# A graph layer's long loops written out, with its update products, node loads and one-hots rearranged

## The diff under test

- The loops over blocks are gone: each engine's program is written out with constant block numbers, and waits compare with constants.
- SyncE sends the list of columns right after the edges, ahead of the store and the loads of the node tiles. The store goes out one block later, and the node loads are three blocks behind the edge block in place of two.
- The edge products use three PSUM banks in turn (ZRING) in place of four. The fourth (bank 3, PRODUCTS) takes the products of every node update; before, they went into the segment bank that had just been copied. TensorE makes them after the second group of the next block in place of the end of the same block.
- The one-hot of a block, one tensor_tensor over 16 tiles (128x768), becomes sixteen tensor_scalar instructions of 128x48 with one scalar per partition, four of them ahead of each group.
- VectorE's steps of the node update have one semaphore each for the second, third and fourth part, hid has two buffers, the third step moves from the third group to the second, the second step from the first group to the third of a block, and the fourth from the first to the last.

```diff
-QUAD = 4
 SUM_LAG = 2
+ZRING = 3
+PRODUCTS = 3
...
-        STEPS = 11
-        X_READ = 9
-        QUADS = (NB - 2 - LISTED) // QUAD
+        SECOND = 5
+        THIRD = 4
+        FOURTH = 2
         UPDATES = NB - LAG + 1
+        LAST_COLUMNS = NB - 2
...
+        def tiles_gathered(b, s):
+            tiles = tiles_with_edges(GROUPS * b + s)
+            return min(tiles, GROUP - COLUMN_TILES[b % 2]) if b >= LISTED and s == GROUPS - 1 else tiles
+        def has_columns(b):
+            return LISTED <= b <= LAST_COLUMNS
+        def column_blocks(b):
+            return (b - LISTED) // 2 + 1
...
-            def fetch(i, half, stores=True, loads_again=True, lists=True):
-                b = block_of(i, half)
+            def fetch(b):
                 sp.wait_ge(z_ready, GROUPS * (b - 2) + GROUPS)
-                sp.dma_start(edge_buf[:, half, :], edgesT[bass.ds(b, 1), :, :].rearrange("a p n -> p (a n)"))\
-                  .then_inc(edges_in[half], 16)
-                if stores:
-                    sp.wait_ge(upd_step, STEPS * (b - 4))
-                    node_store(sp, b - 5, 1 - half, out_stored[1 - half])
-                if loads_again:
-                    sp.wait_ge(upd_step, STEPS * (b - 4) + X_READ)
-                node_load(sp, b - 2, half, node_in[half])
-                if lists:
-                    blocks_copied = i + half - LISTED // 2
-                    sp.wait_ge(dve_columns[1 - half], DVE_PARTS[1 - half] * blocks_copied + 1)
-                    sp.wait_ge(act_columns[1 - half], ACT_PARTS[1 - half] * blocks_copied + 1)
-                    column_list(b + 1, 1 - half)
-            fetch(1, 0, stores=False, loads_again=False, lists=False)
-            fetch(1, 1, stores=False, loads_again=False, lists=False)
-            fetch(2, 0, stores=False, lists=False)
+                sp.dma_start(edge_buf[:, b % 2, :], edgesT[b, :, :]).then_inc(edges_in[b % 2], 16)
+                if b >= LISTED and has_columns(b + 1):
+                    if has_columns(b - 1):
+                        sp.wait_ge(dve_columns[(b - 1) % 2], DVE_PARTS[(b - 1) % 2] * column_blocks(b - 1))
+                        sp.wait_ge(act_columns[(b - 1) % 2], ACT_PARTS[(b - 1) % 2] * column_blocks(b - 1))
+                    column_list(b + 1, (b + 1) % 2)
+                if b >= 6:
+                    sp.wait_ge(fourth_step, FOURTH * (b - 5))
+                    node_store(sp, b - 6, b % 2, out_stored[b % 2])
+                if b >= 3:
+                    load_node(b - 3)
+            def load_node(t):
+                if t >= 2:
+                    sp.wait_ge(third_step, THIRD * (t - 1))
+                node_load(sp, t, t % 2, node_in[t % 2])
+            for b in range(2, LISTED - 1):
+                fetch(b)
             sp.wait_ge(columns_made, 1)
             sp.dma_start(columns_dram, column_i[0:NB, :]).then_inc(columns_out, 16)
             sp.wait_ge(columns_out, 16)
             column_list(LISTED, 0)
-            fetch(2, 1, lists=False)
-            with sp.Fori(0, QUADS) as k:
-                for q in range(QUAD):
-                    fetch(LISTED // 2 + 2 * k + q // 2, q % 2)
-            fetch(NB // 2 - 1, 0)
-            fetch(NB // 2 - 1, 1, lists=False)
+            for b in range(LISTED - 1, NB):
+                fetch(b)
...
-            def copy_segment(i, half, bank):
-                n = block_of(i, half) - LAG
-                act.wait_ge(sums_ready, GROUPS * (n + 1) + GROUPS)
-                if not (isinstance(n, int) and n == 0):
-                    act.wait_ge(roll_done, n)
-                act.activation(seg_sums[:, half, :, :].rearrange("p a n -> p (a n)"), banks[:, bank, 0:2 * SEG], ACT.Copy)\
-                   .then_inc(seg_copied, 1)
-            def relu(i, half, updates=True, roots=True, ahead=False, listed=False, bank=None):
-                b = block_of(i, half)
-                slot = 1 - half
+            def copy_segment(t):
+                act.wait_ge(sums_ready, GROUPS * (t + 1) + GROUPS)
+                if t > 0:
+                    act.wait_ge(roll_done, t)
+                act.activation(seg_sums[:, t % 2, :, :].rearrange("p a n -> p (a n)"), banks[:, seg_bank(t), 0:2 * SEG],
+                               ACT.Copy).then_inc(seg_copied, 1)
+            def relu(b):
+                slot = (b + 1) % 2
                 at = ACT_FIRST[slot]
+                ahead = has_columns(b + 1)
                 if ahead:
                     values = load_columns(slot, at, ACT_CHUNKS[slot][0][0])
                 for s in range(GROUPS):
@@ -477,16 +485,18 @@
                             at += chunks[k]
                         if k == 0:
-                            if s == GROUPS - 1 and listed:
-                                act.wait_ge(columns_in[half], 16 * (i + 2 - LISTED // 2))
-                            act.wait_ge(added[GROUPS * half + s], i + 1)
+                            if s == GROUPS - 1 and has_columns(b + 2):
+                                act.wait_ge(columns_in[b % 2], 16 * column_blocks(b + 2))
+                            act.wait_ge(added[GROUPS * (b % 2) + s], b // 2 + 1)
                             act.activation(msg[:, s, :], msg[:, s, :], ACT.Relu).then_inc(relu_done, 1)
                         if ahead and k < len(following):
                             values = load_columns(slot, at, following[k])
-                    if s == 2 and updates:
-                        copy_segment(i, half, bank)
-                    if s in (1, 3) and roots:
-                        square_root(b - LAG - 1, s // 2)
+                    if s == 2 and b >= LAG:
+                        copy_segment(b - LAG)
+                    if s == 2 and b >= LAG + 2:
+                        square_root(b - LAG - 2, 1)
+                    if s == 3 and b >= LAG + 1:
+                        square_root(b - LAG - 1, 0)
...
-            relu(0, 1, updates=False, roots=False)
-            relu(1, 0, roots=False, bank=seg_bank(0))
-            relu(1, 1, bank=seg_bank(1))
-            relu(2, 0, listed=True, bank=seg_bank(2))
-            for half in range(2):
-                act.nop().then_inc(act_columns[half], 1)
-            relu(2, 1, ahead=True, listed=True, bank=seg_bank(3))
-            with act.Fori(0, QUADS) as k:
-                for q in range(QUAD):
-                    relu(LISTED // 2 + 2 * k + q // 2, q % 2, ahead=True, listed=True, bank=seg_bank(LISTED + q - LAG))
-            relu(NB // 2 - 1, 0, bank=seg_bank(NB - 2 - LAG))
-            relu(NB // 2 - 1, 1, bank=seg_bank(NB - 1 - LAG))
-            square_root(UPDATES - 2, 0)
+            for b in range(1, NB):
+                relu(b)
...
-            def update_tile(n, half, bank, landed_at):
-                pe.wait_ge(node_in[half], landed_at)
-                update(n, products_of(bank), lambda _: xT_buf[:, half, :],
-                       lambda _: seg_sums[:, half, 0, 0:NT], lambda _: seg_sums[:, half, 1, 0:NT])
+            def update_tile(t):
+                pe.wait_ge(node_in[t % 2], 32 * (t // 2 + 1))
+                if t == 0:
+                    pe.wait_ge(consts_in, 16 * 4)
+                else:
+                    pe.wait_ge(second_step, SECOND * t)
+                update(t, products_of(PRODUCTS), lambda _: xT_buf[:, t % 2, :],
+                       lambda _: seg_sums[:, t % 2, 0, 0:NT], lambda _: seg_sums[:, t % 2, 1, 0:NT])
...
+            def run_block(b):
+                half = b % 2
+                early = b < EARLY_BLOCKS
                 block_places = load_places(GROUPS * b - SUM_LAG, GROUPS)
                 for s in range(GROUPS):
                     group = GROUPS * b + s
                     if s == 0:
-                        pe.wait_ge(edges_in[half], 16 * (i + 1))
-                    pe.wait_ge(added[GROUPS * (1 - half) + s], i + half)
+                        pe.wait_ge(edges_in[half], 16 * (b // 2 + 1))
+                    pe.wait_ge(added[(group - ZRING) % RING], (group - ZRING) // RING + 1)
                     if early:
                         pe.wait_ge(turned_back, group + 1)
-                    if turned and s == GROUPS - 1:
-                        pe.wait_ge(dve_columns[half], DVE_PARTS[half] * (i - LISTED // 2 + 1) + 1)
-                        pe.wait_ge(act_columns[half], ACT_PARTS[half] * (i - LISTED // 2 + 1) + 1)
-                    edge_products(s, edge_buf[:, half, :], early=group if early else None,
-                                  turned=turned_x[:, half, :] if turned else None, column_tiles=COLUMN_TILES[half]).then_inc(z_ready, 1)
+                    turned = None
+                    if has_columns(b) and s == GROUPS - 1:
+                        pe.wait_ge(dve_columns[half], DVE_PARTS[half] * column_blocks(b))
+                        pe.wait_ge(act_columns[half], ACT_PARTS[half] * column_blocks(b))
+                        turned = turned_x[:, half, :]
```

(215 more changed lines are left out.)

103 lines of the change are left out of this document (40 added, 63 removed).

## The computation

```python
def layer(x, edge_index, edge_attr, W_msg, b_msg, W_upd, b_upd, gamma, beta):
    src, dst = (edge_index[0], edge_index[1])
    n = x.shape[0]                                           # 12500 nodes, 128 features
    msg_in = jnp.concatenate([x[src], edge_attr], axis=-1)   # 212500 x 256
    msg = jax.nn.relu(msg_in @ W_msg + b_msg)
    summed = jax.ops.segment_sum(msg, dst, num_segments=n)
    counts = jax.ops.segment_sum(jnp.ones((msg.shape[0],), x.dtype), dst, num_segments=n)
    mean_msg = summed / jnp.maximum(counts, 1.0)[:, None]
    h = jnp.concatenate([x, mean_msg], axis=-1) @ W_upd + b_upd
    mu = jnp.mean(h, axis=-1, keepdims=True)
    var = jnp.mean(jnp.square(h - mu), axis=-1, keepdims=True)
    h = (h - mu) * jax.lax.rsqrt(var + 1e-05) * gamma + beta
    return jax.nn.relu(h + x)
# output: layernorm(x + layer(...)), without scale and shift
```

## The kernel as it stood

| | |
|---|---|
| time, median of 3 | 2003.32 us (1994.57 to 2006.13) |
| the profiled execution | 1992.91 us, span 1990.8 us |
| TensorE, matmuls | 1525.1 us busy, 77% |
| TensorE, weight loads | 1455.0 us busy, 73% |
| VectorE | 1417.5 us busy, 71% |
| ScalarE | 1376.6 us busy, 69% |
| GpSimd | 1472.4 us busy, 74% |
| mean granted clock of TensorE | 0.664 |

### Profiler output for the unedited kernel

How to read it: one execution, slowest core, us unless ns; L and a number is a source line. 1 busy time by engine, 2 the same in 40 slices (tenths; PEclk the granted TensorE clock), 3 DMA queues, 4 the chain that set the end, 5 groups by cost and what they waited for, 6 DMA issues and landing times. The chain is left out here.

```text
span 1990.8 us, 51237 instructions
## 1 busy us (share of the span) xinstructions
PE 1525.1 (77%) x9590; PEld 1455.0 (73%) x9591; DVE 1417.5 (71%) x10523; ACT 1376.6 (69%) x11251; POOL 1472.4 (74%) x1526
## 2 busy tenths in 40 slices
PE   6978778778778778778767878778768767678776
PEld 5977677777777767768767878767767767677776
DVE  4477767767767767767767767777767777777775
ACT  0267777777777777777777777777777777777772
POOL 7677777777777777777777777777777777777770
PEclk7976666666666666665667565666766767766666
DMA  9744334343343343343343343343343443433430
GB/s 289 239 141 127 104 127 126 104 126 126 106 126 120 110 127 110 120 126 107 123 126 120 110 127 103 126 127 105 126 126 103 127 126 104 126 119 108 126 118 28
DMA packets 126055, 247.19 MB, mean 124 GB/s; under 512 B 45273, under 2 KB 84500, under 8 KB 112324
## 3 DMA queue, kind: packets, MB, share of 16 engines
q1 hardware_dynamic: 75339, 141.70, 21.6%
q0 software_dynamic: 48480, 99.38, 17.3%
q10 hardware_dynamic: 1921, 3.43, 0.6%
HBM read 231.27 MB, written 13.12 MB: 123 GB/s over the span
## 5 line engine op out<-in xcount | busy, mean ns | idle before, releaser
L563 POOL DMA_INDIRECT rows<-y_rows,src_idx x1419 | 1376.4, 970 | 436.5 <-issue 431.3
L453 ACT ACTIVATE acc<-acc 128x4 uint8 x10512 | 1062.7, 190 | 192.4 <-issue 188.0
L665 PE MATMUL banks<-wm,edge_buf 128*128 128x128 f32 x3328 | 721.9, 378 | 1.0 <-DVE acc L1121 1.0
L1029 DVE COPY acc<-acc 128x4 uint8 x8176 | 646.1, 195 | 44.3 <-issue 44.1
L690 PEld LDWEIGHTS banks<-acc,msg 128*128 128x128 f32 x3328 | 598.0, 269 | 71.7 <-issue 71.3
L690 PE MATMUL banks<-acc,msg 128*128 128x48 f32 x3328 | 591.8, 338 | 62.9 <-DVE banks L928 59.0
L665 PEld LDWEIGHTS banks<-wm,edge_buf 128*128 128x128 f32 x3328 | 613.9, 273 | 18.7 <-issue 1.2
L483 ACT ACTIVATE msg<-msg 128x512 f32<-128x512 f32 x416 | 258.9, 622 | 289.2 <-DVE msg L1086 255.1
L1086 DVE TENSOR_TENSOR msg<-banks,rows 128x512 f32<-128x512 f32 x404 | 276.5, 685 | 233.5 <-DMA acc<-columns_of_blocks 130.0
L703 PE MATMUL banks<-wu,xT_buf 128*120 128x128 f32 x204 | 66.7, 422 | 364.7 <-DVE acc L1033 364.4
L703 PEld LDWEIGHTS banks<-wu,xT_buf 128*120 128x120 f32 x204 | 41.1, 254 | 375.1 <-issue 319.7
(11 more groups left out here) (91 smaller groups left out, 723.4 us busy)
## 6 DMA issues: line engine op xcount, KB each, us to landing
edge_buf<-edgesT SPq DMA_DIRECT2D x104, 1024.0 KB
rows<-y_rows,src_idx POOLq DMA_INDIRECT x1419
acc<-xT SPq DMA_DIRECT2D x25, 256.0 KB, 5.7
y_rows<-acc SPq DMA_DIRECT2D x25, 256.0 KB, 4.8
xT_buf<-xT SPq DMA_DIRECT2D x102, 60.0 KB
x_buf<-x_rows SPq DMA_DIRECT2D x102, 60.0 KB
out<-out_buf SPq DMA_DIRECT2D x102, 60.0 KB
acc<-columns_of_blocks SPq DMA_DIRECT2D x98, 1.0 KB
```

Source lines behind the costliest of these rows:

```text
L453: ins = act.activation(x_bytes[:, 4 * to:4 * to + 4], x_bytes[:, bass.ds(value - COLUMN_BASE, 4)], ACT.Copy)
L563: pool.indirect_dma_start(into[:, j * F:(j + 1) * F], None, table, bass.IndirectOffsetOnAxis(ap=indices[:, tile:tile + 1].bitcast(U32), ax ...
L665: last = pe.matmul(z, edges[:, tile * P:(tile + 1) * P], wm[:, 1, :], start=True, stop=x_cols is None)
L1029: ins = dve.tensor_copy(x_bytes[:, 4 * to:4 * to + 4], x_bytes[:, bass.ds(value - COLUMN_BASE, 4)])
```

## A guess before measuring

GpSimd's gathers were to bound alone after the change. About 5 us of slot waits, 15 to 20 behind the last gather and 20 from shorter gathers, about 42 off 1993, gave 1951, raised to 1955 us; range 1925 to 1988.

## Measured

Faster: a run takes 3.1% less time than it did.

The kernel after takes 1934.6 us (median of 4, 1933.57 to 1936.34); the kernel before, run beside it, 1998.94 us (median of 4, 1982.37 to 2006.13). The ratio is 0.969, with a 95% interval of 0.9626 to 0.9754. The time forecast was 1955 us, with a range of 1925 to 1988 us.

A forecast was written before the change was run, and what follows sets the result against it.

The forecast's parts named there:

- GpSimd becomes the only bound: Over the blocks, consumers lose two waits and GpSimd then bounds alone, at 18.4 us a block, with no gather removed.
- Shorter gathers: On GpSimd, short tensor_scalar one-hots leave perhaps half of the gathers' excess time, a gain of 20 us.
- 38 us excess: Gather time lost by overlapping the large one-hot: 0.026 us x 1467 gathers, from a 970 ns mean.
- Less behind the last gather: At the end of the span, a backlog of one or two groups instead of seven saves 15 to 20 us.
- both of the waits that it named: VectorE's for the column list and TensorE's for the overflow addition, taken out; about 5 us of slot waits mid-run.
- TensorE's wait of 368 us at the update products: TensorE's wait for the overflow addition ahead of the update products, 368.2 us or about 4 us a block, is removed.
- VectorE's wait of 126 us for the list of columns: VectorE's wait for the column list, 126.2 us or 1.3 us a block, is removed.
- The small one-hots: On VectorE, the smaller one-hots may add an estimated 0.5 us a block.
- The way to the slow side: Sixteen one-hot instructions a block make VectorE the bound, 0.3 us a block over today's pace, about 2030 us; slower by over 0.5%: 0.06.

## Afterwards

### Why the prediction was right, and which of its reasons were not

The kernel went from 1998.9 to 1934.6 us, where 1955 was forecast, inside the range of 1925 to 1988. What the change did, in one line: it made GpSimd's gathers shorter, 970 to 947 ns on average (34 us in all), and made the consumers of the gathered rows (TensorE, VectorE, ScalarE) fast enough not to fall behind them (29.3 us after the last gather in place of 46.5). The forecast took 42 us off a profiled time of 1993 us, which gave 1951, and went up to 1955; off the median of 2003 that it had, the same sum would have given 1961. The two traces differ by 57 us.

**GpSimd becomes the only bound: right.** The chain that ended last runs through the gathers for 72% of the span and their gaps for 23%. Their number is unchanged, 1467 with those of the first blocks. They are issued every 1.25 us when nothing holds them, so with 1467 of them and nothing held, the other engines cannot bring the time below that.

**Shorter gathers: right in the mechanism, too small in size.** The forecast gave half of a 38 us excess back, 20 us; 34 us came back. A one-hot instruction of 128x768 with two inputs in SBUF took 0.95 us, and a gather whose start fell into it ended 0.82 us after that instruction did, mostly after 1.5 to 1.6 us in place of 0.94. With that instruction put back into the new kernel, the gathers took 24.5 us more and the kernel 1957.9 us, 23 more, although VectorE was busy for 148 us less. With the sixteen instructions of 128x48 given two inputs in SBUF each, the kernel took 1938.9 us and the gathers 4.8 us more; with the sixteen left as they are but all in a row, it took 1934.8 us, so their place does not matter. So it is mostly the length of the single instruction that costs. The term that was mis-sized was the half of the excess expected to stay: about 4 of the 38 us stayed. It is not that a short instruction is met less often: where each had two inputs in SBUF, 123 gathers began while a group of four ran, and in the kernel before 53 while a large one did. The hold is soon over: those 123 took 0.97 us on average, the 53 took 1.50. Only now and then did a gather wait for a whole group of four (1.27 and 1.34 us). The page "SBUF — State Buffer" of the Trainium skill, section "Who interferes with whom", says that a VectorE instruction with two SBUF inputs contends with a GpSimd instruction that reads SBUF, and that the one that starts first has the port for the whole instruction. The traces agree in the hold to the end of the instruction (1.52 us for a gather whose start lay 0.70 us ahead of that end). The same section takes it as inferred that tensor_tensor leaves the writing of descriptors alone; here the gathers, whose indices lie in SBUF, were held by it.

**Less behind the last gather: right in size, 17.2 us for 15 to 20 forecast,** 46.5 to 29.3 us. Before, GpSimd's lead grew from 2.7 groups to 7 of 8; after, it was 1.9 at 500 us and 1.6 at 1850 us. The size came by another way than the forecast's, and in that there was luck: the loops written out alone, with both of the waits that it named still there, left 28.5 us behind the last gather. With faster gathers and more work on VectorE as well, 42.5 us were left again, and the rest of the change brought that to 29.3.

**What gave the consumers their pace: named in part, and not priced by any run.** The forecast named TensorE's wait of 368 us at the update products (4 us a block) and VectorE's wait of 126 us for the list of columns. With the products put back at the end of the same block, TensorE waited 403 us there again, and the kernel took 1933.8 us, no more than without: a long wait of an engine with time to spare is no cost, and TensorE in the new kernel waits 252 us for relu instead. With the list sent last the kernel took 1938.3 us, 3.7 more, but VectorE's wait for the list did not come back. Both edits were made where GpSimd is the bound, so they show that neither part is needed there by itself, and not what the waits cost before. In the kernel before with loops written out and small one-hots, where VectorE and TensorE are the bound, both waits lie on the chain that ended last: the load of the list is 5% of it, and seven times in 200 us it goes from the overflow addition to the update products.

**The loops: the step that the forecast left out.** In the kernel before, VectorE stopped 23 times for 3.7 us at the turn of a loop of four blocks, 84.7 us, with nothing to wait for, and ScalarE stopped at the same places (3.1 us at the turn shown). Over 100 blocks this is 0.85 us a block; the drift of 4.3 groups between 500 and 1900 us was 4.3/4\*18.4 = 20 us in 76 blocks, 0.26 us a block. So the stops took more than the consumers lacked. Writing out the loops alone gave 1981.2 us against 2006.3 for the kernel before beside it. In the traces all of the gain lies behind the last gather (28.5 in place of 46.5 us), while that gather came 10 us later. The forecast gave the loops no term, though the waits of the kernel before name 84.7 us in 23 times ahead of the one-hot.

**The small one-hots cost more than forecast.** 0.5 us a block was forecast; one row of the sixteen took 2.62 us against 0.95, so 1.7 us a block. Alone in the kernel before, whose consumers had no room, they made the time 2143 us, 7% slower, with 204 us of GpSimd waiting for slots. The way to the slow side that the forecast named was real, but its 2030 us were too few for that part alone. With the loops written out as well, the same part gave 1951.7 us: the time that the loops gave back paid for it.

**The shares.** Loops and one-hots together, without the rest, gave 1951.7 us against 2001.5 for the kernel before beside it, 50 us. The whole change took 1934.6 us, 17 less. In the traces 13 of the 17 us show, all behind the last gather (42.5 against 29.3 us), which ended as early as in the new kernel. Undoing one of the rest at a time costs 0 to 4 us: the place of the products, the order of the list, the spreading of the one-hots (1934.8 us with all sixteen in a row). What gives the 17 us is open: the rearranged order of the update steps, which no run had by itself, or several parts that can stand in for each other, the two waits of the forecast among them. No run undid two of them at once.

### What to carry to other kernels

When two chains run at nearly one pace, count the work of each by time (gathers issued against groups added) before pricing a wait: the drift tells which one is slower, and a large wait in the faster one is worth nothing. For the same reason, putting a part back into a kernel that has room for it shows only that it is not needed there; what it was worth is seen where its chain is the bound. Look for idle time with nothing waited for that comes as often as a loop turns. Where GpSimd issues indirect DMAs without a pause, keep VectorE's instructions with two inputs in SBUF short, and check that VectorE has room for the extra instructions; the same edit was 7% slower alone and 1.2% faster in company.

### What the runs showed of the hardware

- In these traces a large one-hot (two inputs in SBUF) held a gather only if it, or a short addition of the same kind right ahead of it, was already running at the gather's start. A large one-hot that began 0.25 us ahead of a gather held it for 1.52 us in all; one that began 0.22 us after the start of a gather did not touch it (0.94 us). A short addition that ran at the start, with the large one-hot right behind it, held the gather to the end of both (1.84 us).
- An addition of 128x512 with one input in PSUM and one in SBUF held none: 130 gathers of the kernel before began while it ran, 0.13 us or more ahead of its end, and took 0.94 or 0.95 us.
- A held gather ended 0.82 us after the instruction that held it, where an undisturbed one takes 0.94 us in all.
- The turn of a loop of four blocks cost 3.46 us of idle time on VectorE and 3.10 us on ScalarE, at the same turn; written out, VectorE had none ahead of the one-hot (0.1 us in all).
- In the kernel with only the loops written out the gathers were held more, not less (981 ns on average against 970): the same instruction costs by where it falls among the gathers.
